# A Mamba and mixture-of-experts block: h1's normalization statistics by accumulated sums and ScalarE squares, and extra unit-matrix turns

### What does this kernel compute?

```python
def _ln(x, w, b):                       # EPS = 1e-12
    m = x.mean(-1, keepdims=True)
    v = ((x - m) ** 2).mean(-1, keepdims=True)
    return (x - m) * jax.lax.rsqrt(v + EPS) * w + b

def attn(x):
    h = mamba(x)                        # in_proj, conv of 4 taps, silu, scan over 16 states, gate, out_proj
    h = _ln(h + x, ln1_w, ln1_b)        # first normalization of h1
    f = leaky_relu(h @ ffn_w1.T + ffn_b1)
    f = f @ ffn_w2.T + ffn_b2
    return _ln(f + h, ln2_w, ln2_b)     # second normalization of h1

xn = layernorm(x)
out = x + attn(xn) + moe(xn)            # moe: two of eight experts a token, gelu
```

### What does the change do?

VectorE's residual and bias additions become one scalar_tensor_tensor a tile, which also leaves the sum of the tile's rows; bn_stats and bn_aggr of `h1` go. GpSimd makes the negative mean from the sums, ScalarE squares `h1` minus its mean into `h1T` with a sum, and GpSimd goes on from that. TensorE gets, in twelve slots of each chunk, four transposes of the unit matrix into the bank that the next turn overwrites. A number of slots are moved by one to three.

```diff
-        S_INP, S_DT, S_SOFT, S_SKIP = (5, 9, 17, 23), (36, 38, 39, 41), 44, (43, 47, 48, 50)
-        S_GT, S_GELU = (22, 24), 25
+        S_INP, S_DT, S_SOFT, S_SKIP = (5, 9, 17, 23), (35, 38, 39, 41), 44, (43, 46, 48, 50)
+        S_WARM = (4, 6, 11, 14, 23, 24, 25, 33, 35, 38, 39, 54)
+        S_GT, S_GELU = (21, 23), 25
-        S_YT, S_OUT, ... = (6, 8, 16, 18), (12, 13, 20, 22), ...
-        S_M1, S_GATE, S_M2 = ..., (26, 35, 35, 38, 42, 42, 45, 49), (52, 52, 56, 58, 60, 62, 65, 67)
+        S_YT, S_OUT, ... = (6, 7, 15, 18), (12, 13, 20, 22), ...
+        S_M1, S_GATE, S_M2 = ..., (26, 36, 36, 38, 42, 43, 45, 49), (52, 52, 56, 58, 61, 63, 65, 67)
...
 TensorE
+            def keep_busy(bank, n):
+                for k in range(n):
+                    pe.transpose(bank[:, k % G * P:(k % G + 1) * P], ident[:, :], ident[:, :])
             def turn(i):
                 q, j = divmod(i, J)
+                if (i + G) % STEPS in S_WARM:
+                    w.wait_ge(s_sum, i - NHT + 1)
+                    keep_busy(hT[i % NHT], G)
...
 VectorE, attn(c)
-                    dve.tensor_tensor(h1[:, 2 * r:2 * r + 2, :], post_bank(c, 2 * r)[:, :].rearrange("p (j d) -> p j d", j=2),
-                                      xn[b][:, 2 * r:2 * r + 2, :], ALU.add).then_inc(s_hres, 1)
-                yield from stats(2 * c, (at + 26, at + 25, at + 27))
+                    w.wait_ge(s_nm, 2 * c)
+                    for j in (2 * r, 2 * r + 1):
+                        t = dve.scalar_tensor_tensor(
+                            out=h1[:, j, :], in0=post_bank(c, 2 * r)[:, j % 2 * DM:(j % 2 + 1) * DM], scalar=1.0, in1=xn[b][:, j, :],
+                            op0=ALU.mult, op1=ALU.add, accum_out=post_sum[:, j:j + 1])
+                    t.then_inc(s_hres, 1)
...
 (the same with fb2_s in place of xn for the second normalization; stats(2 * c + 1, (at + 52, at + 52, at + 53)) goes)
...
 ScalarE, normalize(n, at), called with at + 28 and at + 57
+                yield at - 5
+                w.wait_ge(s_nm, n + 1)
+                w.wait_ge(s_sq, n)
+                w.wait_ge(s_f2mm, 2 * ((n + 1) // 2))
+                for j in range(J):
+                    t = act.activation(h1T[:, j // 2, j % 2 * DM:(j % 2 + 1) * DM], h1[:, j, :], ACT.Square,
+                                       bias=post_nm[:, j:j + 1], accum_out=post_sq[:, j:j + 1])
+                t.then_inc(s_sq, 1)
...
 GpSimd, rsqrt(n, at), called with at + 23 (was at + 26) and at + 55
+                yield at - 2
+                w.wait_ge(s_hres, 2 * (n + 1))
+                w.wait_ge(s_postrs, 3 * n)
+                pool.tensor_scalar(post_nm[:, :], post_sum[:, :], -1.0 / DM, 1.0, ALU.mult, ALU.mult).then_inc(s_nm, 1)
                 yield at
-                w.wait_ge(s_postst, 2 * (n + 1))
+                w.wait_ge(s_sq, n + 1)
                 w.wait_ge(s_hn, n)
-                pool.tensor_scalar(post_ve[:, :], post_mv[:, :, 1], 1e-12, 1.0, ALU.add, ALU.mult).then_inc(s_postrs, 1)
+                pool.tensor_scalar(post_ve[:, :], post_sq[:, :], 1.0 / DM, 1e-12, ALU.mult, ALU.add).then_inc(s_postrs, 1)
...
 VectorE, pre(c): bn_stats of xn from at - 8 to at - 10, bn_aggr from at - 7 to at - 5
 ScalarE, pre(c): normalization of xn from at - 4 to at - 2; copies of z in attn from at - 10 to at - 12
 GpSimd: pieces of attn, pre and moe moved by one to three slots
```

More of the change, by code:

```diff
@@ L128, in build_block @@
         pre_ve, pre_rs, pre_mr, pre_q = (sb(n, [P, J]) for n in ("pre_ve", "pre_rs", "pre_mr", "pre_q"))
-        post_st, post_mv = sb("post_st", [P, J, 6]), sb("post_mv", [P, J, 2])
-        post_ve, post_rs, post_mr = (sb(n, [P, J]) for n in ("post_ve", "post_rs", "post_mr"))
+        post_sum, post_nm, post_sq, post_ve, post_rs, post_mr = (
+            sb(n, [P, J]) for n in ("post_sum", "post_nm", "post_sq", "post_ve", "post_rs", "post_mr"))
         carry = sb("carry", [P, DS, G])
@@ L167, in build_block @@
              "dt", "u"))
-        (s_zmm, s_zt, s_szm, s_yz, s_ytr, s_yT, s_omm, s_hres, s_postst, s_postrs, s_hn, s_aff, s_h1tr, s_h1T, s_f1mm,
+        (s_zmm, s_zt, s_szm, s_yz, s_ytr, s_yT, s_omm, s_hres, s_nm, s_sq, s_postrs, s_hn, s_aff, s_h1tr, s_h1T, s_f1mm,
          s_fT, s_f2mm, s_resid, s_last) = (sem(n) for n in (
-             "zmm", "zt", "szm", "yz", "ytr", "yT", "omm", "hres", "postst", "postrs", "hn", "aff", "h1tr", "h1T",
+             "zmm", "zt", "szm", "yz", "ytr", "yT", "omm", "hres", "nm", "sq", "postrs", "hn", "aff", "h1tr", "h1T",
              "f1mm", "fT", "f2mm", "resid", "last"))
@@ L183, in pairs_kept @@
             return (c + 1) // CPS * (STEPS // 2)
-        S_INP, S_DT, S_SOFT, S_SKIP = (5, 9, 17, 23), (36, 38, 39, 41), 44, (43, 47, 48, 50)
-        S_GT, S_GELU = (22, 24), 25
+        S_INP, S_DT, S_SOFT, S_SKIP = (5, 9, 17, 23), (35, 38, 39, 41), 44, (43, 46, 48, 50)
+        S_WARM = (4, 6, 11, 14, 23, 24, 25, 33, 35, 38, 39, 54)
+        S_GT, S_GELU = (21, 23), 25
         S_OWN = tuple(S_GELU + LA + 1 + i for i in range(1))
-        S_YT, S_OUT, S_F1, S_F2 = (6, 8, 16, 18), (12, 13, 20, 22), (36, 39, 40, 42), (44, 46, 49, 51)
-        S_M1, S_GATE, S_M2 = (6, 8, 11, 13, 14, 16, 18, 19), (26, 35, 35, 38, 42, 42, 45, 49), (52, 52, 56, 58, 60, 62, 65, 67)
+        S_YT, S_OUT, S_F1, S_F2 = (6, 7, 15, 18), (12, 13, 20, 22), (36, 39, 40, 42), (44, 46, 49, 51)
+        S_M1, S_GATE, S_M2 = (6, 8, 11, 13, 14, 16, 18, 19), (26, 36, 36, 38, 42, 43, 45, 49), (52, 52, 56, 58, 61, 63, 65, 67)
         assert S_M1[-1] < S_GT[0] < S_GT[1] <= S_GELU
@@ L286, in pre @@
                 if c > 2:
-                    yield STEPS * (c - 2) + 47
+                    yield STEPS * (c - 2) + 46
                     w.wait_ge(s_hres, 4 * (c - 2) - 2)
                     load_x(c)
-                yield STEPS * (c - 1) + 38
+                yield STEPS * (c - 1) + 37
                 w.wait_ge(s_brows, c + 1)
@@ L295, in attn @@
             def attn(c):
-                yield STEPS * (c + 1) + 69
+                yield STEPS * (c + 1) + 70
                 w.wait_ge(s_resid, 2 * c + 2)
@@ L603, in pre @@
                 for r in range(2):
-                    yield at - 8 + r - early(c)
+                    yield at - 10 + r - early(c)
                     w.wait_ge(s_x[b], 16 * (c // 3 + 1))
@@ L609, in pre @@
                 t.then_inc(s_prest, 1)
-                yield at - 7 - early(c)
+                yield at - 5 - early(c)
                 w.wait_ge(s_prest, 2 * c + 1)
@@ L657, in pre @@
                     logits()
[L659 to L673, removed]
             def attn(c):
@@ L681, in attn @@
                     w.wait_ge(s_xn, c + 1)
-                    dve.tensor_tensor(h1[:, 2 * r:2 * r + 2, :], post_bank(c, 2 * r)[:, :].rearrange("p (j d) -> p j d", j=2),
-                                      xn[b][:, 2 * r:2 * r + 2, :], ALU.add).then_inc(s_hres, 1)
-                yield from stats(2 * c, (at + 26, at + 25, at + 27))
+                    w.wait_ge(s_nm, 2 * c)
[4 more added lines that the diff above has]
+                    t.then_inc(s_hres, 1)
                 for r in range(2):
-                    yield at + (48, 53)[r]
+                    yield at + (47, 53)[r]
                     w.wait_ge(s_f2mm, 2 * c + r + 1)
@@ L690, in attn @@
                     w.wait_ge(s_wrest, N_WREST)
-                    dve.tensor_tensor(h1[:, 2 * r:2 * r + 2, :], post_bank(c, 2 * r)[:, :].rearrange("p (j d) -> p j d", j=2),
-                                      fb2_s[:, :].unsqueeze(1).to_broadcast([P, 2, DM]), ALU.add).then_inc(s_hres, 1)
-                yield from stats(2 * c + 1, (at + 52, at + 52, at + 53))
+                    w.wait_ge(s_nm, 2 * c + 1)
+                    for j in (2 * r, 2 * r + 1):
+                        t = dve.scalar_tensor_tensor(
+                            out=h1[:, j, :], in0=post_bank(c, 2 * r)[:, j % 2 * DM:(j % 2 + 1) * DM], scalar=1.0, in1=fb2_s[:, :],
+                            op0=ALU.mult, op1=ALU.add, accum_out=post_sum[:, j:j + 1])
+                    t.then_inc(s_hres, 1)
             def finish():
@@ L758, in pre @@
                 for r in range(2):
-                    yield at - 4 + r - early(c)
+                    yield at - 2 + r - early(c)
                     w.wait_ge(s_prers, 6 * c + 4)
@@ L795, in pre @@
                     act.activation(xs[p][:, :, :], xs[p][:, :, :], ACT.Silu).then_inc(s_xs, 1)
-                yield at + 35
+                yield at + 33
                 w.wait_ge(s_xpmm, c + 1)
@@ L829, in normalize @@
             def normalize(n, at):
+                yield at - 5
[6 more added lines that the diff above has]
+                t.then_inc(s_sq, 1)
                 for r in range(2):
                     yield at + r
-                    w.wait_ge(s_postrs, 4 * (n + 1))
+                    w.wait_ge(s_postrs, 3 * (n + 1))
                     for j in (2 * r, 2 * r + 1):
@@ L841, in attn @@
                 for j in range(J):
```

(44 more changed lines are left out.)

### Where does the old version spend its time?

The page is one execution under the profiler, slowest core; times in us unless marked ns, Lnnn a source line. Parts: engine busy times, 40 slices in busy tenths (PEclk is TensorE's granted clock), DMA queues, the critical chain, the costliest instruction groups (busy, mean ns, idle before and its releaser), DMA issues. The chain is left out here.

```text
span 2300.8 us, 29007 instructions
## 1 busy us (share of the span) xinstructions
PE 1983.6 (86%) x9474; PEld 1332.6 (58%) x9474; DVE 2158.5 (94%) x2877; ACT 1478.8 (64%) x2135; POOL 1751.8 (76%) x1443
## 2 busy tenths in 40 slices
PE   6789897988989899897988989899797988989786
PEld 3456474655647466474665647466474655647564
DVE  4989999999999999999999999999999999999992
ACT  6556757657576666756667576666756657576641
POOL 3687786978779587786878878697786967878771
PEclk8879899999999899999998989999999998999898
DMA  4111211212122122211222122222212222122210
GB/s 142 60 56 42 84 53 59 69 61 84 55 70 69 55 70 60 86 52 57 65 65 83 56 70 69 60 68 63 83 51 63 62 63 81 56 70 60 61 55 9
DMA packets 103642, 149.49 MB, mean 65 GB/s; under 512 B 10914, under 2 KB 53427, under 8 KB 103364
## 3 DMA queue, kind: packets, MB, share of 16 engines
q1 hardware_dynamic: 103492, 147.64, 21.2%
HBM read 138.43 MB, written 9.18 MB: 64 GB/s over the span
## 5 line engine op out<-in xcount | busy, mean ns | idle before, releaser
L911 POOL TENSOR_TENSOR bu<-xs,bbc 128x1024 f32<-128x1024 f32 x512 | 1204.5, 2357 | 206.8 <-DVE hrows L565 168.5
L743 ACT ACTIVATE dA_ps<-dt,alog_s 128x512 f32<-128x512 f32 x1008 | 685.5, 688 | 614.6 <-DVE hrows L565 609.6
L337 PE MATMUL hT<-ident,hrows 128*128 128x128 f32 x4096 | 637.0, 287 | 196.8 <-DVE y L577 195.5
L337 PEld LDWEIGHTS hT<-ident,hrows 128*128 128x128 f32 x4096 | 497.4, 147 | 494.7 <-DVE y L577 226.5
L577 DVE SCALAR_TENSOR_TENSOR y<-hT,cT,y 128x512 f32<-128x512 f32 x1024 | 744.5, 727 | 34.9 <-PE hT L337 32.2
L565 DVE TENSOR_TENSOR_SCAN hrows<-dA_ps,carry,bu 128x512 f32<-128x512 f32 x504 | 641.4, 1273 | 3.8 <-ACT dA_ps L743 2.9
L565 DVE TENSOR_TENSOR_SCAN hrows<-dA_ps,bu 128x512 f32<-128x512 f32 x504 | 609.9, 1210 | 9.7 <-ACT dA_ps L743 8.2
L520 PE MATMUL moe_ps<-xnT,m1w 128*128 128x512 f32 x512 | 245.6, 602 | 29.2 <-ACT hid L884 29.2
L541 PE MATMUL moe_ps<-m2w,hid 128*128 128x256 f32 x1024 | 249.3, 389 | 0.0
L541 PEld LDWEIGHTS moe_ps<-m2w,hid 128*128 128x128 f32 x1024 | 187.7, 192 | 42.7 <-issue 21.3
L1044 POOL TENSOR_TENSOR hid<-hid,grow 128x512 f32<-128x512 f32 x128 | 176.2, 1387 | 3.3 <-ACT hid L897 3.0
(11 more groups left out here) (176 smaller groups left out, 2305.6 us busy)
## 6 DMA issues: line engine op xcount, KB each, us to landing
bbc<-b_rows SPq DMA_DIRECT2D x256, 256.0 KB, 3.3
grow<-g_rows SPq DMA_DIRECT2D x128, 256.0 KB, 3.5
m1w<-in_m SPq DMA_DIRECT2D x128, 128.0 KB, 2.0
xn<-in_x SPq DMA_DIRECT2D x16, 512.0 KB, 5.3
xres<-in_x SPq DMA_DIRECT2D x16, 512.0 KB, 4.9
out_y<-hres SPq DMA_DIRECT2D x15, 512.0 KB, 3.2
win_s<-in_win SPq DMA_DIRECT2D x1, 1024.0 KB
f_s<-in_f SPq DMA_DIRECT2D x2, 512.0 KB
```

The lines of the kernel that those rows point to most:

```text
L337: t = pe.transpose(hT[i % NHT][:, g * P:(g + 1) * P], hrows[:, (q * G + g) % NH, j * P:(j + 1) * P], ident[:, :])
L743: act.activation(dA_tile(s), dt[c % 2][:, g, :], ACT.Exp, scale=nega[:, g, n:n + 1]).then_inc(s_dA, 1)
L911: pool.tensor_tensor(bu[i % NBU][:, :, :], xs[c % 2][:, 2 * half:2 * half + 2, :], bbc[q % NBB][:, :].unsqueeze(1).to_broadcast([P, 2, T]) ...
```

### How long did it take before?

| | |
|---|---|
| median of three runs | 2304.18 us |
| profiled execution, own time / span | 2302.64 us / 2300.8 us |
| TensorE busy | 1983.6 us, 86% |
| VectorE busy | 2158.5 us, 94% |
| ScalarE busy | 1478.8 us, 64% |
| GpSimd busy | 1751.8 us, 76% |
| mean granted TensorE clock | 0.938 of full speed |
| VectorE in one chunk, 1036 to 1172 us | 133.73 us of 136 |
| TensorE in that chunk | 119.11 us of 136 |
| VectorE waiting for the turned states (L577 for L337) | 32.2 us in all |

### What happened to the run time?

New time over old: 1.0026, so close to no change.

The changed kernel took 2310.03 us (median of 20 runs, 2303.68 to 2313.91) against 2304.15 us of the kernel before (20 runs beside them): ratio 1.0026, 95% interval 1.002 to 1.0033. It is slower by a quarter of a per cent. The profiled execution has a span of 2305.9 us against 2300.8 us, and a mean granted TensorE clock of 0.946 against 0.938.

The account below looks back on a forecast made before the run. The prediction took VectorE, busy for 94% of the span, to bound the kernel. From 2304 us it took 30 of net relief and added 8 given back: 2282 us, with 2256 to 2314 in 8 cases of 10.

Parts of the forecast that it names:

- The relief of VectorE: On VectorE's queue: 100 us of additions and statistics off, 128 summing additions and perhaps their reads on; net 22 to 37 us, about 30.
- A summing addition of 256 elements: On VectorE, 128 scalar_tensor_tensor with a sum: 430 to 460 ns each, 55 to 59 us in all.
- its accumulator read: On VectorE, if each sum needs a separate read: 60 to 150 ns each, 8 to 19 us.
- a microsecond off VectorE is worth about a microsecond: Whole kernel: VectorE is hardly idle in a steady chunk, so its relief shortens the time equally wherever other engines can follow.
- 8 us given back: Around slots 23 to 25, where removed bn_stats had filled VectorE's time while ScalarE caught up: about 8 us of relief lost.
- the strongest way to the other side: Squares at slot 23 delay Exp tiles by all 3.1 us in 16 chunks: plus 50 us, 2324 us; slower had 0.22.
- the squares at 3.1 us a chunk: On ScalarE, squares of 586 ns plus 185 ns of reading each: 3.1 us a normalization, 99 us in all.
- The extra unit-matrix turns: On TensorE, 768 added transposes, mostly in idle time and holding up the clock: counted as zero.

### Why was the prediction wrong in its direction?

The forecast was 2282 us, faster; the kernel took 2310.03 us against 2304.15 us, slower by 0.26%. The time lay inside the stated range of 2256 to 2314 us.

The relief of VectorE was forecast well in size. The prediction expected 22 to 37 us less on its queue: 100 us of additions and statistics off, 128 additions with a sum and a read of it on. Its busy time fell by 38.6 us. A summing addition of 256 elements has a mean of 420 ns, where 430 to 460 were estimated, and its accumulator read 84 ns, where 60 to 150 were allowed. (The estimate took 727 ns for 512 elements and a fixed 200 ns; half the width is then 464 ns and not 430 to 460. The measured pair, 727 and 420 ns, puts the fixed part near 113 ns.)

The step that failed is the next one: that a microsecond off VectorE is worth about a microsecond, less 8 us given back. All of it was given back: VectorE's idle time grew by 43.7 us, from 142.3 to 186.0 us. The main cause is ScalarE, which the change made later at two places of each chunk where VectorE waits for it: VectorE's waits for Exp tiles and for the convolution's first tap, both made by ScalarE, grew by 28.3 and 16.2 us, 44.5 us together.

By the slots in which a chunk runs (64 in each of 16 chunks), the larger of the two places is the first of the two normalizations. Half of the relief, about 19 us, belonged to it, and 8 us of that were to be lost; instead the nine slots around Gelu became 1.00 us longer in each chunk, 16 us in all. The bn_stats and bn_aggr of that normalization stood in slots 25 to 27, where ScalarE does Gelu and Silu with three table loads and ends last; VectorE was 97% busy there (16.57 of 17 us) and yet not the limit, since the statistics filled time in which it would have waited: behind them it still waited 0.40 us for the Exp after Silu, and 1.66 us once they were gone. The squares, meanwhile, went right ahead of that block. With the four squares left out the kernel took 2285.67 us, 24 us less than the changed kernel. With the statistics of that one normalization put back on VectorE in place of the squares it took 2304.5 us, and the nine slots around Gelu 21.58 us instead of 22.46 us; against the run without either, 1.8 us of VectorE's work lengthened them by 0.7 us.

The prediction had seen this path and named it as the strongest way to the other side, at 2324 us, with all of the squares' time paid. It put the squares at 3.1 us a chunk; four of them took 2.0 us, since the next square starts while the read of the sum before it runs (497 and 187 ns, but 0.49 us from one to the next). It put at nothing the wait for the mean, which GpSimd makes from VectorE's sums while ScalarE's queue stands: 0.92 us ahead of the first normalization's squares in each chunk but the last, and 85.3 us over both normalizations. Leaving the squares out took away both, 2.9 us, and gave 1.5 us. The mechanism was right and was given too small a chance: it was weighted at 8 us, a sixth of its full price, although the row showed ScalarE busy for 16.31 of 17 us, which leaves no room to hide in. The Trainium skill, "ScalarE: Activation LUTs", section "What ACT_TABLE_LOAD costs", gives 280 + 0.833 N ns for an ACTIVATE with a pointer bias; at N = 256 that is an estimate of 493 ns, and the trace agrees with 497 ns.

The second place is the boundary of two chunks. Here a term was missing: the moved slots. The prediction took them as neutral. ScalarE's copies of z, two slots earlier, wait at the head of its queue for products that TensorE makes later: idle time before them rose from 18.7 to 112.9 us. The normalization of the next chunk's input now stands between the Silu of the gate and the load of Exp's table. Here is ScalarE at the boundary of two chunks after the change:

```profile
1142.44 0.60 ACT L852 ACTIVATE gz<-side_ps 128x512 f32<-128x512 f32 x1 [3.35 <-PE side_ps L447]
...
1151.64 1.91 ACT L855 ACTIVATE gz<-gz 128x2048 f32<-128x2048 f32 x1
1153.46 1.08 ACT L761 ACTIVATE xn<-xn,pre_mr,pre_rs 128x256 f32<-128x256 f32 x2
1154.55 1.28 ACT L742 ACT_TABLE_LOAD   x1
1155.84 0.69 ACT L742 ACTIVATE dA_ps<-dt,alog_s 128x512 f32<-128x512 f32 x1
1156.47 1.08 ACT L761 ACTIVATE xn<-xn,pre_mr,pre_rs 128x256 f32<-128x256 f32 x2
```

The Exp at 1155.84 us is what VectorE waited 0.94 us for; the normalization took 1.08 us ahead of it. Slot 1 of a chunk grew by 1.0 us. With the first normalization's statistics on VectorE and both of these moves undone the kernel took 2286.85 us, 17.6 us less than with the moves and 0.74% faster than the kernel before (interval 0.58% to 0.91%). Undoing the second move alone made it slower, 2330.11 us. That ScalarE, still held up by the copies, then had no room left for the normalization ahead of the Silu fits the traces but is argued; the copies alone were not moved back.

By the runs the order of the two places is the other way: putting the statistics back gave 5.5 us, undoing the moves behind that 17.6 us. Some of this is TensorE's clock: with the statistics back, four chunks of the trace lost 1.6 us each to a fall of the granted clock from 2.4 to 1.2 GHz just ahead of a turn, with the moves undone as well two, and after the change one. So both places are shown, and their shares are not settled.

The extra unit-matrix turns were counted as zero. That is near: without them the kernel took 2307.03 us, and neither VectorE's wait for turned states (44.7 us against 42.3 us with them) nor the stretch around Gelu differed for the better. They were to hold up the clock around Gelu, where it was 0.70 of full speed; there it stayed at 0.70.

What did pay was the place of the second normalization: slots 52 to 63, where its statistics stood, became 1.37 us shorter in each chunk. No run changed that normalization alone, and other work was moved in these slots too, so that the share of the statistics is not shown. Summed over a chunk: 1.37 us won there, 1.00 us lost around Gelu, 0.55 us in the eight slots behind the boundary and about 0.2 us elsewhere, 0.4 us lost in all. Times 16 that is about the 6 us of the result; the start, the first two chunks and the last are not in these means. The 0.55 us is 1.0 us of slot 1, less a loss that the change was spared in its trace: in those eight slots VectorE waited 7.3 us for turned states before, in six chunks in which TensorE's clock had just fallen to its lower level, and 1.6 us after, in one.

### What carries over to other kernels?

An engine that is 97% busy in a stretch need not be its limit: ask what its next instructions wait for once the work is gone, stretch by stretch, before a busy microsecond is priced as a microsecond of time. Work should not be moved onto an engine just ahead of its longest unbroken block; the same move can pay in one place of a loop and lose in another, so each occurrence is priced alone. A copy moved ahead of the slot of its producer holds everything behind it in its queue. Before a late slot is put down to an edit, compare the granted clock just ahead of it with that of the same slot in other chunks.

### What did the runs show of the hardware?

In one slot of each chunk VectorE's scan reads its decay from the tile `own` in SBUF, and so has both of its tensors there. These scans and GpSimd's multiplications held each other up, whichever started second. Before, the scan over `own` began at 1079.19 us and took 1.27 us; a GpSimd multiplication of 512 elements that began 0.04 us later took 2.30 us, where the median of such is 1.27 us. After, GpSimd was first, and it was the scan that waited: 1.59 us in the chunk shown, beside a GpSimd instruction that ended at 1080.00 us, 1.09 us before the scan. With the squares left out a scan took 3.00 us and ended 1.08 us behind GpSimd's. The profile counts the held time as busy: it shows in the length of the instruction and not as a wait. GpSimd's instruction before the change, and the one that held the scan after it:

```profile
1079.23 2.30 POOL L1044 TENSOR_TENSOR hid<-hid,grow 128x512 f32<-128x512 f32 x1
```

```profile
1077.64 2.36 POOL L919 TENSOR_TENSOR bu<-xs,bbc 128x1024 f32<-128x1024 f32 x1
```

All 16 such scans, one line for each form (ns min/median/max); before:

```profile
L565 DVE TENSOR_TENSOR_SCAN hrows<-own,bu x8: 1218/1218/1747, 112.8 to 2044.2; 128x512 f32<-128x512 f32 x8
L565 DVE TENSOR_TENSOR_SCAN hrows<-own,carry,bu x8: 1271/1276/1276, 251.4 to 2174.7; 128x512 f32<-128x512 f32 x8
```

and after:

```profile
L574 DVE TENSOR_TENSOR_SCAN hrows<-own,bu x8: 1491/1774/1784, 112.9 to 2046.4; 128x512 f32<-128x512 f32 x8
L574 DVE TENSOR_TENSOR_SCAN hrows<-own,carry,bu x8: 1578/1592/2061, 248.7 to 2176.2; 128x512 f32<-128x512 f32 x8
```

In busy time this took 6.6 us of the relief (20.5 us to 27.1 us for 16 scans). Of the kernel's time it need not have taken any: in the chunk with the scan of 1.59 us VectorE waited another 1.66 us for an Exp tile right behind it. The Trainium skill, "SBUF — State Buffer", section "SBUF: two separate sides", describes the pair of ports that VectorE and GpSimd share as an exclusive lock, held for a whole instruction by whichever starts first, where VectorE's instruction has two SBUF inputs and GpSimd's reads SBUF. The trace agrees: the second one ended about 1.1 us behind the first in all three cases.

TensorE's granted clock has two levels in these traces, 2.4 and 1.2 GHz. In the kernel with the first normalization's statistics back, four products of 128x512 took 3.35 us in a chunk in which it was 1.2 GHz (0.50 from 1295 to 1298 us), and 1.98 us in the chunk before, where it was 2.4 GHz; the scan slot behind them took 4.72 us against 3.09 us.
